# Front by tiles, q/k bias inside the normalising product, later constants issued behind the feature ones, new instruction orders

**Trace summary.** The page is one execution under the profiler, slowest core; times in us unless marked ns, Lnnn a source line. Parts: engine busy times, 40 slices in busy tenths (PEclk is TensorE's granted clock), DMA queues, the critical chain, the costliest instruction groups (busy, mean ns, idle before and its releaser), DMA issues.

```text
span 98.0 us, 2235 instructions; the slowest of 8 cores (97.0 to 98.0 us)
## 1 busy us (share of the span) xinstructions
PE 84.2 (86%) x854; PEld 56.7 (58%) x854; DVE 70.0 (71%) x199; ACT 53.6 (55%) x125; POOL 32.7 (33%) x57
## 2 busy tenths in 40 slices
PE   5997995799998959978989999999698999998910
PEld 1334663679995413653766778743465576866900
DVE  1142756999596699889794757589998795673881
ACT  3204519924401245769899535499559989804500
POOL 6023999300022254966000142008558000142040
PEclk9999999999999999999999999999999999999995
DMA  1999999700000000000000000000000000000001
GB/s 30 210 235 296 302 315 313 287 12 0 7 0 10 0 0 0 0 0 3 0 7 0 0 0 7 0 0 0 3 0 0 3 7 0 0 0 0 7 0 54
DMA packets 1595, 5.16 MB, mean 53 GB/s; under 512 B 176, under 2 KB 688, under 8 KB 1328
## 3 DMA queue, kind: packets, MB, share of 16 engines
q1 hardware_dynamic: 1296, 4.57, 15.9%
q10 hardware_dynamic: 288, 0.44, 1.6%
HBM read 4.88 MB, written 0.13 MB: 51 GB/s over the span
## 4 chain that ended last, share of the span: by engine, by line
PE 40%; DVE 24%; issue 13%; ACT 8%; DMA 8%; POOL 4%; POOLq 1%; ACTq 0%; DVEq 0%
DMA feat_sb<-feat_in 8%; PE ps L1039 5%; PE ps L1208 4%; PE ps L1161 3%; PE ps L991 3%; PE ps L1234 3%; PE ps L1123 3%; PE ps L1171 3%; DVE b_mx L772 3%; PE ps L1190 2%; PE ps L1199 2%; POOL rstd L304 2%; ACT a_f L440 2%; DVE b_ra L604 2%; DVE b_rb L604 2%
## 5 line engine op out<-in xcount | busy, mean ns | idle before, releaser
L991 PE MATMUL ps<-zeros 128*128 128x512 bf16 x52 | 17.0, 444 | 1.2 <-DVE zeros L623 1.2
L304 POOL TENSOR_TENSOR rstd<-st,pow_cols 128x1 f32<-128x1 f32 (+1 forms) x11 | 6.2, 563 | 27.2 <-DVE st L621 23.6
L487 ACT ACTIVATE b_p<-ps,b_nb,b_rnn 128x128 f32<-128x128 f32 x32 | 12.0, 457 | 0.8 <-DVE b_nb L604 0.7
L1123 PE MATMUL ps<-b_sb,hT 128*128 128x512 f32 x24 | 11.8, 605 | 0.2 <-ACT hT L408 0.2
L991 PEld LDWEIGHTS ps<-zeros 128*128 128x128 bf16 x52 | 6.0, 117 | 7.0 <-issue 3.7
L374 POOL TENSOR_TENSOR xb<-xa,c_sb 128x128 f32<-128x128 f32 x4 | 1.8, 453 | 19.7 <-DVE xa L607 19.6
L349 POOL TENSOR_TENSOR b_ra<-b_ra,b_rb 128x512 f32<-128x512 f32 x4 | 5.1, 1278 | 8.8 <-DVE b_rb L604 8.8
L1039 PE MATMUL ps<-a_f 64*128 64x128 f32 x96 | 6.2, 278 | 1.7 <-DVE a_f L676 1.7
L1039 PEld LDWEIGHTS ps<-a_f 64*128 64x128 f32 x96 | 5.6, 188 | 2.5 <-DVE a_f L676 2.5
L1234 PE MATMUL ps<-c_hT,c_sb 128*128 128x128 f32 (+1 forms) x48 | 6.4, 281 | 0.3 <-ACT c_hT L509 0.3
L440 ACT ACTIVATE a_f<-ps,quad 128x512 f32<-128x512 f32 x8 | 5.5, 786 | 2.0 <-PE ps L1025 2.0
(11 more groups left out here) (136 smaller groups left out, 194.0 us busy)
## 6 DMA issues: line engine op xcount, KB each, us to landing
b_sb<-b_in SPq DMA_DIRECT2D x2, 1024.0 KB, 13.7
c_sb<-c_in SPq DMA_DIRECT2D x2, 601.0 KB, 14.6
rot_sb<-rot_in SPq DMA_DIRECT2D x1, 512.0 KB, 8.6
attn_sb<-attn_in SPq DMA_DIRECT2D x1, 448.0 KB, 7.5
first_sb<-first_in ACTq DMA_DIRECT2D x1, 256.0 KB, 4.1
feat_sb<-feat_in ACTq DMA_DIRECT2D x1, 170.0 KB, 7.6
x<-x_in SPq DMA_DIRECT2D x1, 128.0 KB, 3.8
result<-f_y SPq DMA_DIRECT2D x2, 64.0 KB, 1.6
```

The costliest lines, as they stand in the source:

```text
L304: return G.tensor_tensor(rstd[:, u:u + width], var, pow_cols[:, 1:2].broadcast_to([P, width]), ALU.pow)
L487: last = A.activation(b_p[:, u, n], s_home[u][half][:, (n % HP) * KEYS:(n % HP + 1) * KEYS], ACT.Exp, bias=b_nb[:, u, n:n + 1], scale=b_rn ...
L991: T.matmul(home, zeros[:, 0:P], zeros[:, 0:home.shape[-1]], start=True, stop=True)
L1123: T.matmul(home[u], hT[:, u * P:(u + 1) * P], b_w[l]["wqkv"][:, z * INNER:(z + 1) * INNER], start=True, stop=True).then_inc(done, 1)
```

**Old kernel.**

| what | before |
| --- | --- |
| median of 3 runs | 100.41 us (100.2 to 100.73) |
| the profiled execution, device time | 99.76 us |
| its span on the slowest core | 98.0 us (8 cores: 97.0 to 98.0) |
| TensorE matmul busy | 84.2 us (86%) x854 |
| VectorE busy | 70.0 us (71%) x199 |
| ScalarE busy | 53.6 us (55%) x125 |
| GpSimd busy | 32.7 us (33%) x57 |
| mean granted TensorE clock, 8 cores | 0.986 to 1.000 |
| moved by DMA | 5.16 MB, nearly all in the first 20 us |

**Task.**

```python
x = x + layernorm(attn(layernorm(x)))        # feature attention
x = x + layernorm(ffn(layernorm(x)))         # two window-attention layers

# attn: 16 heads of 8, features of 2 x 32
q, k, v = split(x @ Wqkv + bqkv)
xn = x / max(norm(x), 1e-12)                  # for q and for k, by head
arg = clip(xn @ omega * sqrt(2 s) - s, -20, 20)
feat = exp(arg) / sqrt(32) * sqrt(max(weight, 0))
out = causal_sum(q_feat, k_feat, v) / den     # then @ Wout + bout

# one layer of ffn, twice: shift, q/k/v, l2norm, rotary, windows of 64
o = softmax(q @ k.T, masked) @ v
x = x + o @ wo
h = layernorm(shift(x)) @ w1 + b1             # a, g = split(h)
x = x + (a * gelu(g)) @ w2 + b2
```

**Modification.**

- SyncE issues x at once, and the packs `attn`, `rot`, `b` and `c` only after `feat` has landed.
- From the transposed x on, the front works by tile: each tile has its own PSUM bank for the transpose, its own copy, its own bank for q and k side by side, its own sum, floor, logarithm, exponential and product. The logarithm and the exponential of a tile stand next to each other in ScalarE's list.
- `a_qk` and the VectorE additions that filled it are gone: the product adds the bias to q or k from PSUM and multiplies with the inverse norm in one instruction, one for each of q and k of each tile.
- The v products stand ahead of the sums in TensorE's list, and the filler ahead of the features is 4 matmuls instead of 12. The features of tile t wait for that tile's products only.
- The clip has one semaphore for each tile instead of one for both.
- The orders of the calls at the ends of the lists of all four compute engines are new.

```diff
@@ SyncE
             sp.dma_start(x1[:], x_in).then_inc(x_loaded, 16)
+            sp.wait_ge(feat_loaded, 16)
             sp.dma_start(attn_sb[:], attn_in).then_inc(attn_loaded, 16)
@@ ScalarE
-            act.wait_ge(xnT_ps, UPS)
-            copy(xnT[:], xnT_home).then_inc(xnT_sb, 1)
+            for u in tiles:
+                act.wait_ge(xnT_ps, u + 1)
+                copy(xnT[:, u * P:(u + 1) * P], xnT_home[u]).then_inc(xnT_sb, 1)
...
-            for z in range(2):
-                act.wait_ge(aqk_ps, z + 1)
-                A.activation(a_sq[:, z], qk_home[z], ACT.Square,
-                             bias=feat["a_bk" if z else "a_bq"]).then_inc(asq_sb, 1)
+            for u in tiles:
+                act.wait_ge(aqk_ps, u + 1)
+                for z in range(2):
+                    A.activation(a_sq[:, u, z], qk_home[u][:, z * P:(z + 1) * P], ACT.Square,
+                                 bias=feat["a_bk" if z else "a_bq"]).then_inc(asq_sb, 1)
...
-            for z in range(2):
-                act.wait_ge(ass_sb, z + 1)
-                A.activation(a_ss[:, z], a_ss[:, z], ACT.Ln, scale=LN_SHIFT).then_inc(aln_sb, 1)
-            for z in range(2):
-                act.wait_ge(aln_sb, z + 1)
-                A.activation(a_rn[:, z], a_ss[:, z], ACT.Exp, scale=-0.5, bias=unshift_col[:]).then_inc(arn_sb, 1)
+            for u in tiles:
+                act.wait_ge(ass_sb, u + 1)
+                A.activation(a_ss[:, u], a_ss[:, u], ACT.Ln, scale=LN_SHIFT).then_inc(aln_sb, 1)
+                act.wait_ge(aln_sb, u + 1)
+                A.activation(a_rn[:, u], a_ss[:, u], ACT.Exp, scale=-0.5, bias=unshift_col[:]).then_inc(arn_sb, 1)
@@ VectorE
-            for z in range(2):
-                dve.wait_ge(asq_sb, z + 1)
-                V.tensor_scalar(a_qk[:, z], qk_home[z], feat["a_bk" if z else "a_bq"], None,
-                                ALU.add).then_inc(aqk_sb, 1)
-            for z in range(2):
-                dve.wait_ge(ass_ps, z + 1)
-                V.tensor_scalar(a_ss[:, z], ss_home[z], NORM_FLOOR, None,
+            for u in tiles:
+                dve.wait_ge(ass_ps, u + 1)
+                V.tensor_scalar(a_ss[:, u], ss_home[u], NORM_FLOOR, None,
                                 ALU.max).then_inc(ass_sb, 1)
...
-            for z in range(2):
-                dve.wait_ge(arn_sb, z + 1)
-                mult(a_qkn[:, z], a_qk[:, z], a_rn[:, z]).then_inc(aqkn_sb, 1)
+            for u in tiles:
+                dve.wait_ge(arn_sb, u + 1)
+                for z in range(2):
+                    V.scalar_tensor_tensor(out=a_qkn[:, u, z], in0=qk_home[u][:, z * P:(z + 1) * P],
+                                           scalar=feat["a_bk" if z else "a_bq"], in1=a_rn[:, u, z * P:(z + 1) * P],
+                                           op0=ALU.add, op1=ALU.mult).then_inc(aqkn_sb, 1)
@@ TensorE
-            for z in range(2):
-                T.matmul(qk_home[z], a_wqkv[:, z * CH:(z + 1) * CH], xnT[:],
-                         start=True, stop=True).then_inc(aqk_ps, 1)
+            for u in tiles:
+                pe.wait_ge(xnT_sb, u + 1)
+                for z in range(2):
+                    last = T.matmul(qk_home[u][:, z * P:(z + 1) * P], a_wqkv[:, z * CH:(z + 1) * CH],
+                                    xnT[:, u * P:(u + 1) * P], start=True, stop=True)
+                last.then_inc(aqk_ps, 1)
...
-            idle(12, feat_home[0][0])
+            idle(4, feat_home[0][1])
             pe.wait_ge(omega_ready, 2)
-            pe.wait_ge(aqkn_sb, 2)
@@ the calls at the end of TensorE's list, the first of its changes (some 20 calls move in this list)
             past_scores(1)
+            values(1, 0, 0)
+            out_of_a(0, 0)
             own_scores(1, 1)
-            out_of_a(0, 0)
-            values(1, 0, 0)
+            values(1, 1, 0)
             values(1, 0, 1)
-            values(1, 1, 0)
             values(1, 1, 1)
-            hidden_turned(0, 0, 1)
-            out_of_a(1, 4)
+            hidden_turned(0, 0, 5)
+            out_of_a(1, 0)
             hidden_there(0, 0, 0)
-            project(0, 0, 2)
             project(0, 0, 1)
             project(0, 0, 0)
+            project(0, 0, 2)
```

More of the change, by code:

```diff
@@ L155, in build @@
         xnT = sb("xnT", [P, SEQ])
[L156 to L160, removed]
+        a_sq = sb("a_sq", [P, UPS, 2, P])
+        a_ss = sb("a_ss", [P, UPS, 2 * P])
+        a_rn = sb("a_rn", [P, UPS, 2 * P])
+        a_qkn = sb("a_qkn", [P, UPS, 2, P])
         a_v = sb("a_v", [P, UPS, STEPS_A * (4 * QUAD + A_DIM)])
@@ L206, in build @@
             v_zeroed v_ones ones_ready edge_ready masks_ready tables_ready
-            x_mean x_var x_rstd xn_ready xnT_ps xnT_sb aqk_ps av_ps aqk_sb asq_sb av_sb ass_ps
-            ass_sb aln_sb arn_sb aqkn_sb feat_ps feat_exp feat_clip own_ps past_ps own_masked past_out sums_ps den_floored
+            x_mean x_var x_rstd xn_ready xnT_ps xnT_sb aqk_ps av_ps asq_sb av_sb ass_ps
+            ass_sb aln_sb arn_sb aqkn_sb feat_ps feat_exp own_ps past_ps own_masked past_out sums_ps den_floored
             den_ready ao_sb ay_ps y_centred x1_ready xc_ready
@@ L218, in build @@
          v_zeroed, v_ones, ones_ready, edge_ready, masks_ready, tables_ready,
-         x_mean, x_var, x_rstd, xn_ready, xnT_ps, xnT_sb, aqk_ps, av_ps, aqk_sb, asq_sb, av_sb, ass_ps,
-         ass_sb, aln_sb, arn_sb, aqkn_sb, feat_ps, feat_exp, feat_clip, own_ps, past_ps, own_masked, past_out, sums_ps, den_floored,
+         x_mean, x_var, x_rstd, xn_ready, xnT_ps, xnT_sb, aqk_ps, av_ps, asq_sb, av_sb, ass_ps,
+         ass_sb, aln_sb, arn_sb, aqkn_sb, feat_ps, feat_exp, own_ps, past_ps, own_masked, past_out, sums_ps, den_floored,
          den_ready, ao_sb, ay_ps, y_centred, x1_ready, xc_ready,
@@ L232, in build @@
         mean_ready = [sem(f"mean_ready{u}") for u in range(UPS)]
+        feat_clip = [sem(f"feat_clip{u}") for u in range(UPS)]
         var_ready = [sem(f"var_ready{u}") for u in range(UPS)]
@@ L244, in heads @@
             return t.rearrange("p (h d) -> p h d", d=DIM)
-        xnT_home, v_home = cols(7, 0, SEQ), cols(6, 0, SEQ)
-        qk_home, ss_home = [cols(4, 0, SEQ), cols(5, 0, SEQ)], [cols(2, 0, SEQ), cols(3, 0, SEQ)]
+        xnT_home, v_home = [cols(7, 0, P), cols(0, 0, P)], cols(6, 0, SEQ)
+        qk_home, ss_home = [cols(4 + u, 0, 2 * P) for u in tiles], [cols(4 + u, 2 * P, 2 * P) for u in tiles]
         feat_home = [[cols(4 * t + k, 0, BANK) for k in range(4)] for t in tiles]
@@ L379, in _ @@
             inverse_root(1, LN_Y)
-            values_gathered(0, 0)
             inverse_root(1, LN_X1)
@@ L383, in _ @@
             queries_summed(0, 0)
+            values_gathered(0, 0)
             queries_summed(0, 1)
@@ L528, in _ @@
             hidden_low(0, 0)
-            values(0, 0)
             squares(0, 0, 1)
             squares(0, 0, 0)
+            values(0, 0)
             hidden_high(0)
@@ L534, in _ @@
             norms_inverted(0, 0, 1)
+            squares(0, 1, 1)
             squares(0, 1, 0)
             values(0, 1)
-            squares(0, 1, 1)
             keys_turned(0, 0)
             queries_turned(0, 0)
+            norms_inverted(0, 1, 1)
             norms_inverted(0, 0, 0)
-            norms_inverted(0, 1, 1)
             queries_turned(0, 1)
@@ L559, in _ @@
             affine(0, 1)
+            gates_gelu(0, 1, 0)
             hidden_low(1, 0)
-            gates_gelu(0, 1, 0)
             gates_gelu(0, 1, 1)
@@ L564, in _ @@
             squares(1, 0, 1)
-            A.preload_act_table_set("natural_log_exp_and_others")
-            hidden_low(1, 1)
             squares(1, 0, 0)
             hidden_high(1)
+            hidden_low(1, 1)
+            A.preload_act_table_set("natural_log_exp_and_others")
             norms_inverted(1, 0, 1)
+            squares(1, 1, 0)
             values(1, 0)
-            squares(1, 1, 0)
+            values(1, 1)
             squares(1, 1, 1)
@@ L574, in _ @@
             queries_turned(1, 0)
-            values(1, 1)
             norms_inverted(1, 1, 1)
@@ L585, in _ @@
             out_turned(1, 0, 0)
+            weights_turned(1)
             out_turned(1, 0, 1)
-            weights_turned(1)
             gelu_loaded(1)
@@ L591, in _ @@
             affine(1, 0)
+            gates_gelu(1, 0, 0)
             affine(1, 1)
-            gates_gelu(1, 0, 0)
             gates_gelu(1, 0, 1)
@@ L676, in features_clip @@
                 V.tensor_scalar(a_f[:, t, k], a_f[:, t, k], quad[:, 6:7], quad[:, 7:8],
-                                ALU.max, ALU.min).then_inc(feat_clip, 1)
+                                ALU.max, ALU.min).then_inc(feat_clip[t], 1)
             def causal(t, half):
@@ L865, in _ @@
             inverted(0)
+            causal(1, 0)
             divided(0)
-            causal(1, 0)
             y_stats(0)
@@ L872, in _ @@
             x1_stats(0)
+            inverted(1)
             x1_normalised(0)
-            inverted(1)
             divided(1)
```

(102 more changed lines are left out.)

**Forecast.** The stage before the feature products was taken as bound by the feature constants' transfer, then by the normalised x. 100.41 less 2.6 us there, with later orders at zero, gave 97.8 us, range 96.2 to 99.4.

**After the run.** New time over old: 0.9755, so faster.

The changed kernel took 98.09 us, median of 4 runs, beside 100.47 us for the kernel before on the same chip: a ratio of 0.9755 with a 95% interval of 0.9718 to 0.9792. Measured again on another chip the ratio was 0.9824 (0.9748 to 0.9900). The profiled execution took 98.12 us (before: 99.76), its span on the slowest core was 96.2 us (98.0).

The account below looks back on a forecast made before the run.

Parts of the forecast that it names:

- the new orders: Later stages: the new orders move work of equal cost, taken as worth zero, plus or minus 1 us.
- the landing: Before the feature products: holding back the attention, rotation and weight transfers lands the feature constants at 5.5 to 6 us.
- this next bound: Front: after the constants the normalised x binds; opening fillers end at about 7.15, so the transposes stay near 7.0.
- the sum of the front: First copy at 7.25 to first feature product at about 10.9 instead of 13.60; first stage worth about 2.6 us.
- bias additions: Front, VectorE: the separate bias additions go, 0.87 us of VectorE, within the first stage's 2.6 us.
- The strongest way to a slower kernel: In the two window-attention layers, swapped instructions wait about 0.4 us each in eight places, giving 101.0 us; chance of slower 0.06.

**Why the prediction was nearly right in the sum, and where a step of it failed.**

The forecast was 97.8 us, 2.6 less than before, all of it gained ahead of the feature products; measured were 98.09 us, 2.4 less (ratio 0.9755, 0.9718 to 0.9792). The place was right, but the front gave only 1.7 to 1.9 us. That the sum came within 0.3 us is partly luck: the new orders (0.3 to 0.4 us) and rarer falls of TensorE's clock (up to 0.5), neither of which was counted on, made up for most of what was missing.

**The main cause.** The first feature product starts 1.7 us earlier (13.32 to 11.63 us in the median of the eight cores), and the rest of the kernel, which hangs on it, moves with it. With the wait for the feature constants and the tiled front but all the old orders, the kernel took 98.57 us beside 100.05. The tiled front, with its fewer fillers, has the larger share: it moves that product by 1.2 us with the constants still late and by 1.0 us on top of the early ones, the wait moves it by 0.7 us alone and by 0.4 to 0.6 on top of the tiles. Before, the feature constants landed 7.6 us after their issue, while 4.2 MB of later constants (448, 512, 2 x 1024 and 2 x 601 KB), issued without a wait, were moving too; with those held back they took 4.9. That was foreseen, and the landing too (5.5 to 6 us; 5.76 in the median core).

**The early constants alone buy little.** With one waiting line added to the kernel before (the later constants are issued only after the feature constants have landed), it took 99.61 us beside 100.05: the first square came 0.66 us earlier and not the 2.6 us by which the constants did, because it then waited for the transposed x, which stands behind the opening fillers (in five of the eight cores) or x's own landing (in the other three). The prediction saw this next bound but put the transposes at about 7.0, the end of the opening fillers; they came at 6.5 in the changed kernel (6.47 in the median core, 6.79 before). In five of its eight cores, the slowest among them, they waited for the normalised x and not for the fillers, and x is first read between 3.4 and 4.3 us by core in the kernels with the wait, between 3.4 and 4.8 in those without.

**The step that failed is the sum of the front.** From the first copy to the first feature product it counted about 3.6 us (7.25 to 10.9), and the trace has 4.83 us (6.83 to 11.66). What was left out is mostly the q and k matmuls and the time from one engine's end to the next one's start. Read from start to start in the changed kernel: copy to first square 1.08 us (counted 0.74), first square to sum 0.77 (0.56), sum to floor 0.71 (0.35), floor to logarithm 0.52 (0.41), logarithm to exponential 0.45 (0.47), exponential to product 0.55 (0.45), product to feature matmul 0.75 (0.60). So in the slowest core the features moved by 1.94 us, not 2.6, and it would have been less, had the first copy not come 0.4 us ahead of the 7.25 that was counted.

**The tiles were worth what the old order of the work cost.** From the first square to the first feature product 4.41 us became 3.74. In the slowest cores the logarithm to the exponential became 0.38 us shorter (0.83 to 0.45), as one logarithm stands ahead of the first exponential and not two, and the product to the feature matmul 0.45 us (1.20 to 0.75), as one tile's products (0.61 us) stand ahead of the features where both tiles' did (1.05 us). Two squares ahead of a sum in place of one cost 0.26 us (0.51 to 0.77). With the tiled front alone and late constants the kernel took 99.81 us beside 100.50. VectorE's 0.87 us of bias additions are gone, but they ran while the head sums were still being made, so little of that was on the path: from sum to floor 0.83 us became 0.71.

Fewer fillers ahead of the features (4 instead of 12) were needed for this, which the prediction didn't weigh. Before, the twelve fillers ahead of the features were within 0.03 us of holding them up. An estimate from the trace of the changed kernel: the last of its four started at 10.29 and they are 0.216 us apart, so that with twelve the last would start near 12.02 and the feature product, 0.31 us behind it as with the waiting line alone, at 12.33 instead of 11.66. That is the whole 0.67 us. No run has the tiled front with twelve fillers.

**The new orders are small but not zero.** The prediction took them as zero, give or take 1 us. Put alone on the kernel before they gave 100.18 us beside 100.05, nothing measurable. In the traces the stretch from the first feature product to the first write of the output tile is 80.87 us with everything and 81.20 with the old orders (medians of the eight cores, single ones of the changed kernel 80.7 to 81.4). Two parts of it changed in every kernel alike: from layer 1's residual to the first maximum of layer 2, 18.41 instead of 18.80 us (every kernel with the new orders has 18.41 or 18.42), and from there to layer 2's residual 11.78 instead of 11.58. So the new orders gain 0.39 us between the layers and lose 0.20 in the second, and the rest is a tenth here and there.

**What the prediction didn't have at all** is that the time is that of the slowest of eight cores, and that single cores lose 0.9 us when TensorE's clock falls for a few microseconds. With the transfers unheld this befell 64 of 408 cores, with them held back 3 of 136. In the kernel before, on one chip, executions with such a core took 100.09 us and those without 99.52, so up to half a microsecond of the gain in the median lies there. The profiled cores give 2.1 us from the kernel before to the changed one (94.58 to 92.50 at the first write of the output, medians), 1.7 of it at the features and 0.4 behind them; over all compared executions the median core's span went from 97.45 and 97.62 us (two chips) to 95.75 and 95.65, 1.7 to 2.0 us less, beside 2.4 and 1.9 us less time in the two measurements. That the falls are rarer is counted; why they are isn't shown. One fall came after a stretch in which TensorE was busy for 0.88 of 2 us, but idle time ahead of the tile's scores doesn't decide it alone: two cores of the kernel before were idle there for 1.75 us without a break, and one with the new orders alone for 2.03 us, and all three kept a mean clock of 0.99 or more. With only the waiting line added that idle time (1.2 to 1.7 us by core) was about as long as before (1.2 to 1.8), and the falls were rare all the same. That stays open.

**The strongest way to a slower kernel** was that swapped instructions in the two layers wait in front of ready work. It didn't happen: in each of three pairs of kernels that differ in the orders alone, the stretch behind the first feature product was shorter with the new ones (81.26 to 81.10 us, 81.54 to 81.19, 81.20 to 80.87).

**What to carry to other kernels.**

A transfer at the head of the chain of waits is first a question of what shares the DMA engines with it: one wait, so that constants wanted 10 us later are issued behind it, brought the landing from 7.6 to 4.9 us. But price the next bound before you book the gain: here the line alone moved the work by a quarter of what it moved the transfer, 0.66 of 2.6 us, and with the work behind it cut by tiles it moved it by no more (0.4 to 0.6 us); the rest of the 1.7 us is the tiles' own. When such a path is shortened, look at the fillers on it too: they are timed for the old path and can hold up the new one. In a sum of short instructions on alternating engines count from start to start in a similar stretch of the trace, not by durations: over seven steps the difference was 1.2 us here, a third of the sum.

**What the runs showed of the hardware that was not expected.**

- With all transfers issued at once, 170 KB took 7.2 to 7.6 us to land in the slowest cores; with those behind it held back 3.2 to 4.9 us. 448 KB issued after the hole took 3.2 to 4.7 us in place of 6.8 to 7.5.
- The opening 14 fillers took 5.96 us in the slowest core of one kernel and 5.34 in that of another, with the same instructions, and they differ as much between the cores of one execution. In the longer case they start 0.43 us apart throughout; in the shorter the last ones are 0.2 us apart. Where x is there early, what is queued behind them moves by as much.
- About one core in six (64 of 408) of the kernels that load all at once had a mean granted clock under 0.985; with the later transfers held back it was one in 45 (3 of 136). The two traces that caught a fall, one of either kind, show it between 15 and 23 us, at 0.50 for a part of it.
